# Dividing the closing stages of four graph layers between VectorE and GpSimd

## The chip, the cores and the metric

The kernel runs on one core of one Trainium2 chip. The metric is the device time of one execution, in microseconds; lower is better. Engines are called by their names: TensorE (PE in the profile), VectorE (DVE), ScalarE (ACT), GpSimd (POOL), SyncE (SP, which here only issues transfers).

## The reference

A residual network of four pairs of layers over 3125 nodes with 256 features and 50000 edges. Each pair is a graph layer and a feed-forward layer; both are added to x. The graph layers of L0, L1 and L2 are attention over the edges with 8 heads; L2 applies two of them, one behind the other, with every node as a neighbour of its own. L3's takes the edges' features in too. Cut to what the change touches:

```python
x = x + _L0_gnn_ref(_layernorm(x), ...)       # relu(sum_edges(alpha * h[src]) + bias)
x = x + _L0_ffn_ref(...)
x = x + _L1_gnn_ref(_layernorm(x), ...)       # sum_edges(alpha * h[src])
x = x + _L1_ffn_ref(...)
x = x + _L2_gnn_ref(_layernorm(x), ...)       # gat_conv(gat_conv(x) + b1) + b2, with own loops
x = x + _L2_ffn_ref(...)
x = x + _L3_gnn_ref(_layernorm(x), ...)       # sum_edges(alpha * (v[src] + e)) + x @ Ws + bs
x = x + _L3_ffn_ref(...)
# alpha = e_exp / (segment_sum(e_exp, dst)[dst] + eps)
```

The division by the sum of a node's weights is not done for each edge: weighted rows and weights are summed for each node, and the quotient is taken once per node and head, in the stages that this change is about.

## The kernel before

The nodes lie in 25 tiles (NT) of 128 partitions, so x is a buffer of 128 x 25 x 256 values. One program runs on five engines, each with its own queue of instructions; they are ordered by semaphores that are written out by hand, and a barrier of all engines stands at the end of every block (`nc.Block()`).

A graph layer is worked off in three steps: the nodes' projections, a loop over the edges (`gat_edges`, or for L3 `edge_values`, `segment_softmax` and `aggregate_values`), and a closing stage. The edge loop leaves, for every node, the sum of weighted rows and of weights in `acc`: for each of the 8 heads 32 sums and behind them the sum of weights (`HC` = 33 values a head, `HW` = 264 a row). L3's loop leaves two such buffers, `accs`, with 256 sums and the 8 weights behind them. In L3's loop (`aggregate_values`, line 1271) VectorE weighs 3 and GpSimd 5 of each 8 steps' rows.

The closing stages are `finish_gat` (L0, L1, L2a, L2b; the last two are the two attentions of L2) and `finish_edges` (L3). All their large instructions are on VectorE and go over the 25 tiles at once; each waits for the one before it (`Chain.link` waits for the instruction's own semaphore; `note` only counts, and `settle` waits for all that were noted):

- L0: quotient `r` (two small instructions), product of sums and quotient into `res` (line 1414), plus bias (1437), maximum with 0 and addition to x in one instruction (1439).
- L1: `r`, product (1414), addition to x (1443). No bias.
- L2a: ten small instructions on the coefficients `share` with an exponential on ScalarE among them, product (1428), wait for the nodes' own rows `own_h`, which SyncE loads from the stage's start (1391), their product (1431), sum of the two (1434), plus bias into `mid` (1437).
- L2b: the same, but the bias is added to x by GpSimd, over all 25 tiles, as soon as it has landed (1403), and the result is added to x at the end (1443).
- L3: sum of the two buffers (1365), `r`, the product in eight instructions, one a head (1370), addition to x (1372).

Of the kernel before, what the change touches and what calls it, by code (L numbers as in the profile page):

```python
# [11 lines left out]
ALU = mybir.AluOpType  # L12
# [3 lines left out]
P = 128  # L16
N_NODES = 3125
D = 256
# [1336 lines left out]

def finish_edges(nc, K, name, accs, eps):
    acc = accs[0]
    with Phase(nc, name) as ph:
        r = ph.sb("r", [P, NT, HEADS])
        dv = ph.sem("dv")  # L1360
        with nc.Block() as block:
            @block.vector
            def _(dve):
                ch = Chain(dve, dv)
                ch.link(nc.vector.tensor_tensor(acc[:, 0:NT, :], acc[:, 0:NT, :], accs[1][:, 0:NT, :], ALU.add))
                ch.link(nc.vector.tensor_scalar(r[:], acc[:, 0:NT, D:D + HEADS], eps, None, ALU.add))
                ch.link(nc.vector.reciprocal(r[:], r[:]))
                for h in range(HEADS):
                    part = acc[:, 0:NT, h * C:(h + 1) * C]
                    ch.note(nc.vector.tensor_tensor(part, part, bcast(r[:, :, h], C), ALU.mult))  # L1370
                ch.settle()
                ch.link(nc.vector.tensor_tensor(K.x[:], K.x[:], acc[:, 0:NT, 0:D], ALU.add))


def finish_gat(nc, K, name, acc, eps, bias, out, relu=False, add=True, own_rows=None, own=None):


    with Phase(nc, name) as ph:
# [5 lines left out]
        dv, bias_in, own_in, biased, to_exp, exp_made = (ph.sem(s) for s in ("dv", "bias_in", "own_in", "biased", "to_exp", "exp_made"))  # L1384
        with nc.Block() as block:
# [13 lines left out]
            if bias is not None and add and not relu:  # L1399
                @block.gpsimd  # L1400
                def _(pool):
                    pool.wait_ge(bias_in, 16)
                    nc.gpsimd.tensor_tensor(out[:], out[:], b[:].unsqueeze(1).to_broadcast([P, NT, D]), ALU.add).then_inc(biased, 1)

            @block.vector
            def _(dve):
                ch = Chain(dve, dv)
                by_head = acc[:, 0:NT, 0:HW].rearrange("p t (h c) -> p t h c", c=HC)
                den = by_head[:, :, :, C]
                flat = res[:, :, 0:D]  # L1410
                if own_rows is None:
                    ch.link(nc.vector.tensor_scalar(r[:], den, eps, None, ALU.add))
                    ch.link(nc.vector.reciprocal(r[:], r[:]))
                    ch.link(nc.vector.tensor_tensor(flat.rearrange("p t (h c) -> p t h c", c=C), by_head[:, :, :, 0:C], bcast(r[:], C), ALU.mult))
                else:
# [12 lines left out]
                    ch.note(nc.vector.tensor_tensor(flat.rearrange("p t (h c) -> p t h c", c=C), by_head[:, :, :, 0:C], bcast(share[:, 0], C), ALU.mult))  # L1428
                    dve.wait_ge(own_in, 16)
                    mine = own_h[:].rearrange("p t (h c) -> p t h c", c=HC)[:, :, :, 0:C]  # L1430
                    ch.note(nc.vector.tensor_tensor(mine, mine, bcast(share[:, 1], C), ALU.mult))
                    ch.settle()
                    by_row = flat.rearrange("p t (h c) -> p t h c", c=C)
                    ch.link(nc.vector.tensor_tensor(by_row, by_row, mine, ALU.add))
                if bias is not None and (relu or not add):
                    dve.wait_ge(bias_in, 16)
                    ch.link(nc.vector.tensor_tensor(flat if relu else out[:], flat, b[:].unsqueeze(1).to_broadcast([P, NT, D]), ALU.add))
                if relu:
                    ch.link(nc.vector.scalar_tensor_tensor(out[:], flat, 0.0, out[:], ALU.max, ALU.add))
                elif add:  # L1440
                    if bias is not None:
                        dve.wait_ge(biased, 1)
                    ch.link(nc.vector.tensor_tensor(out[:], out[:], flat, ALU.add))
# [1735 lines left out]
```

## Time and profile before

| what | value |
|---|---|
| three runs | 7659.45, 7660.56, 7709.65 us |
| median of the runs | 7660.56 us |
| the profiled execution | 7682.47 us, of which the span is 7680.6 us |
| mean granted clock of TensorE in it | 0.786 of full speed |

The span goes from the first to the last instruction; the time has 1.9 us around it. All rows of the profile come from the one profiled execution, which took 21.9 us longer than the median.

### The profile page before, as it was taken

To read this page: it belongs to the slowest core of one execution; us is meant where nothing else is said; L and a number is where in the kernel's file an instruction comes from. 1 tells how busy PE (TensorE), PEld (TensorE's weight loads), DVE (VectorE), ACT (ScalarE), POOL (GpSimd) and SP (SyncE) were. 2 spreads that over 40 slices of the span, in tenths; PEclk is the share of its full clock that TensorE was granted. 3 is DMA by queue.
4 is the path that set the end of the run, shared out by engine and by line. 5 is a ranking of instruction groups with operands and counts; after the bars stand their busy time and mean duration, and the time that the engine had idled before them with its cause. 6 is when DMAs were issued, how large, how long until landed. Compare 5 with 4: busy or idle time off the path is not lost. (4 is left out here: it accounts for less than half of the span.)

```text
span 7680.6 us, 80247 instructions
## 1 busy us (share of the span) xinstructions
PE 4970.6 (65%) x19379; PEld 3455.8 (45%) x19380; DVE 3923.9 (51%) x8363; ACT 2371.1 (31%) x5731; POOL 2887.3 (38%) x2918
## 2 busy tenths in 40 slices
PE   1466657726666655666366654777789655557899
PEld 1344434524444544444244433444468533336677
DVE  4355562345555445555455565656621588778111
ACT  0233321213333223333233332444422122246333
POOL 1544413334443024443344433555400277633000
PEclk9677768857777877777677775888889766678899
DMA  4444414334443023434344331111100499954100
GB/s 111 126 124 125 119 38 118 98 95 118 119 120 96 13 73 115 121 119 102 107 120 121 118 100 24 27 27 27 17 17 6 158 378 388 329 154 139 17 12 21
DMA packets 563282, 817.74 MB, mean 106 GB/s; under 512 B 108537, under 2 KB 441942, under 8 KB 562790
## 3 DMA queue, kind: packets, MB, share of 16 engines
q0 software_dynamic: 141088, 377.21, 17.9%
q1 hardware_dynamic: 418554, 425.23, 17.4%
q10 hardware_dynamic: 3312, 11.85, 0.4%
q8 instruction: 93, 1.52, 0.1%
q14 instruction: 235, 1.93, 0.1%
HBM read 656.93 MB, written 157.49 MB: 106 GB/s over the span
## 5 line engine op out<-in xcount | busy, mean ns | idle before, releaser
L774 POOL DMA_INDIRECT l_edges_stage<-l_h_rows,src_t x832 | 793.1, 953 | 879.9 <-DVE l_edges_msg L893 538.8
L1081 PE MATMUL l_edges_ps_sum<-l_edges_msg,l_edges_hot 128*128 128x264 f32 x1664 | 621.1, 519 | 357.9 <-DVE l_attn_acc L912 166.4
L2442 POOL DMA_INDIRECT l_edge_kv<-l_kv_rows,src_t x416 | 469.6, 1129 | 702.1 <-POOLq L2350 557.4
L2857 POOL DMA_INDIRECT l_gate_edges_srow<-l_gate_src_rows,l_gate_edges_idx x512 | 484.6, 947 | 424.2 <-DVE l_gate_edges_val L2914 190.8
L1081 PEld LDWEIGHTS l_edges_ps_sum<-l_edges_msg,l_edges_hot 128*128 128x128 f32 x1664 | 369.6, 247 | 530.5 <-issue 243.6
L2993 PE MATMUL l_gate_edges_ps<-l_gate_edges_wide,l_gate_edges_hot_lo 128*128 128x500 f32 x1024 | 509.7, 657 | 117.6 <-ACT l_gate_edges_hot_lo L2950 93.2
L774 POOL DMA_INDIRECT l2a_edges_stage<-l2a_h_rows,src_t x416 | 395.8, 952 | 440.8 <-DVE l2a_edges_msg L893 270.0
L774 POOL DMA_INDIRECT l2b_edges_stage<-l2b_h_rows,src_t x416 | 397.3, 955 | 431.0 <-DVE l2b_edges_msg L893 263.0
L2495 PE MATMUL l_edge_ps_q<-l_q_q,l_edge_hot 128*128 x832 | 348.5, 592 | 294.4 <-issue 215.8
L1081 PE MATMUL l2a_edges_ps_sum<-l2a_edges_msg,l2a_edges_hot 128*128 128x272 f32 x832 | 311.4, 519 | 182.3 <-issue 77.1
L1081 PE MATMUL l2b_edges_ps_sum<-l2b_edges_msg,l2b_edges_hot 128*128 128x272 f32 x832 | 312.6, 519 | 167.4 <-issue 87.9
L2495 PEld LDWEIGHTS l_edge_ps_q<-l_q_q,l_edge_hot 128*128 128x128 f32 x832 | 236.4, 297 | 406.5 <-issue 359.0
L912 DVE TENSOR_TENSOR l_attn_acc<-l_attn_acc,l_edges_ps_sum 128x264 f32 x832 | 350.4, 421 | 83.8 <-DVE l_attn_acc L912 33.4
L2993 PEld LDWEIGHTS l_gate_edges_ps<-l_gate_edges_wide,l_gate_edges_hot_lo 128*128 128x128 f32 x1024 | 216.2, 217 | 370.9 <-issue 226.7
L2621 DVE SCALAR_TENSOR_TENSOR x<-l_experts_psb,l3f_g,x 128x256 f32<-128x256 f32 x200 | 96.8, 484 | 436.2 <-PE l_experts_psb L2652 436.2
L2919 DVE TENSOR_TENSOR l_gate_edges_wide<-l_gate_edges_hot_hi,l_gate_edges_val 128x500 f32<-128x500 f32 x512 | 305.6, 669 | 2.2
L1081 PEld LDWEIGHTS l2a_edges_ps_sum<-l2a_edges_msg,l2a_edges_hot 128*128 128x128 f32 x832 | 182.8, 244 | 269.5 <-issue 133.6
L2685 ACT ACTIVATE l_experts_hT<-l_experts_psa,l_experts_sc_pair 128x320 f32<-128x320 f32 x320 | 195.6, 611 | 336.7 <-PE l_experts_psa L2643 316.8
L1081 PEld LDWEIGHTS l2b_edges_ps_sum<-l2b_edges_msg,l2b_edges_hot 128*128 128x128 f32 x832 | 180.5, 243 | 260.1 <-issue 153.4
L2948 ACT ACTIVATE l_gate_edges_hot_lo<-col,l_gate_edges_nlo 128x128 f32<-128x128 f32 x512 | 156.6, 389 | 439.9 <-DMA l_edges_rel_b<-rel_rows 216.1
L985 ACT COPY l_edges_e_s<-l_edges_ps_e 128x512 f32<-128x512 f32 x96 | 56.3, 586 | 715.8 <-remote 531.2
L893 DVE TENSOR_TENSOR l_edges_msg<-l_edges_stage,l_edges_ps_p 128x1056 f32<-128x1056 f32 x208 | 259.5, 1247 | 19.2 <-issue 19.2
(775 smaller groups left out, 11048.2 us busy)
## 6 DMA issues: line engine op xcount, KB each, us to landing
l_edge_e<-e_rows SPq DMA_DIRECT2D x416, 128.0 KB
l_val_rows<-l_edge_vj SPq DMA_DIRECT2D x104, 512.0 KB
l_agg_stage<-l_val_rows SPq DMA_DIRECT2D x52, 1024.0 KB, 5.6
l_edges_rel_b<-rel_rows SPq DMA_DIRECT2D x52, 512.0 KB
l_edges_ea<-in_edge_attr SPq DMA_DIRECT2D x48, 512.0 KB
e_rows<-l_edges_e_s SPq DMA_DIRECT2D x48, 512.0 KB, 5.6
l_experts_w<-in_L_ffn_w SPq DMA_DIRECT2D x32, 512.0 KB, 5.0
l_gate_edges_lo_b<-l_gate_edges_lo_rows SPq DMA_DIRECT2D x64, 256.0 KB
```

What stands on the lines that cost most here:

```text
L774: nc.gpsimd.indirect_dma_start(out=stage[:, c % SL, u, :], out_offset=None, in_=h_rows, in_offset=bass.IndirectOffsetOnAxis(ap=K.src_t[:, ...
L893: nc.vector.tensor_tensor(msg[:, g % 2, :, 0:HW].rearrange("p u (h c) -> p u h c", c=HC), stage[:, i % SL, g * GR:(g + 1) * GR, 0:HW].rear ...
L912: nc.vector.tensor_tensor(to, to, ps_sum[u][:], ALU.add).then_inc(added, 1)
L1081: nc.tensor.matmul(ps_sum[u][:], hot[:, g, u, :], msg[:, g % 2, u, :], start=True, stop=True).then_inc(summed, 1)
L2442: nc.gpsimd.indirect_dma_start(out=kv[:, m, u, :], out_offset=None, in_=kv_rows, in_offset=bass.IndirectOffsetOnAxis(ap=K.src_t[:, n * EB ...
L2495: last = nc.tensor.matmul(ps_q[2 * s + u // 2][:, u % 2, :], hot[:, s, u * P:(u + 1) * P], q[:, bass.ds(ids[n % 4 * EB + u], 1), :].rearra ...
L2621: nc.vector.scalar_tensor_tensor(acc[:, tile, :], psb[(v * GT + t) % 2][:], gates[:, tile, bass.ds(j * 2 + v // NG, 1)], acc[:, tile, :], ...
L2685: nc.scalar.activation(hT[l][:, v % 2, f, half * HALF:half * HALF + cols], psa[n % NA][:, 0:cols], ACT.Relu, bias=sc_pair[:, 1, l, v // NG ...
L2857: nc.gpsimd.indirect_dma_start(out=srow[:, n % 4, u, :], out_offset=None, in_=src_rows, in_offset=bass.IndirectOffsetOnAxis(ap=idx[:, n * ...
L2919: nc.vector.tensor_tensor(wide[:, s, u], bcast(hot_hi[:, n % 3, u, :], GV), val[s][:, u, :].unsqueeze(1).to_broadcast([P, NT, GV]), ALU.mu ...
L2948: nc.scalar.activation(hot_lo[:, s, u, :], K.col[:], ACT.Abs, bias=nlo[:, n * GB + u:n * GB + u + 1]).then_inc(near_lo, 1)
L2993: nc.tensor.matmul(flat, hot_lo[:, n % 2, u, :], wide[:, n % 2, u].rearrange("p t f -> p (t f)"), start=False, stop=False).then_inc(summed, 1)
```

## The change

Each closing stage is divided by tiles: VectorE works on tiles 0 to 15 (`NEAR_TILES`), GpSimd on tiles 16 to 24 (`FAR_TILES`), each in a chain of its own with the same operations. VectorE computes the quotient or the coefficients for all tiles and then raises `inv_made`, for which GpSimd waits. The order inside a stage changes in these points:

- L0's fused maximum-and-addition becomes two instructions on either engine.
- L2's first product now stands behind the wait for the own rows, on both engines.
- L2b's bias is added to x by either engine for its own tiles, ahead of the first product (`ahead`): by GpSimd before it waits for `inv_made`, by VectorE after it has raised it.
- L3's two buffers are added for the weights alone first; the quotient follows; then the sums, the product in one instruction in place of eight, and the addition to x. GpSimd adds its sums without waiting for the quotient.

```diff
--- before.py
+++ after.py
@@ -1353,23 +1353,44 @@
                         nc.tensor.matmul(ps[u][:], hot[:, n % 2, u, :], msg[:, n % 2, u, :], start=True, stop=True).then_inc(summed, 1)
 
 
+NEAR_TILES, FAR_TILES = slice(0, 16), slice(16, NT)
+
+
+def tiles_of(ts):
+    return ts.stop - ts.start
+
+
 def finish_edges(nc, K, name, accs, eps):
     acc = accs[0]
     with Phase(nc, name) as ph:
         r = ph.sb("r", [P, NT, HEADS])
-        dv = ph.sem("dv")
+        dv, inv_made, far = (ph.sem(s) for s in ("dv", "inv_made", "far"))
+
+        def rows(eng, ch, ts):
+            ch.link(eng.tensor_tensor(acc[:, ts, 0:D], acc[:, ts, 0:D], accs[1][:, ts, 0:D], ALU.add))
+
+        def scale_and_add(eng, ch, ts):
+            part = acc[:, ts, 0:D].rearrange("p t (h c) -> p t h c", c=C)
+            ch.link(eng.tensor_tensor(part, part, bcast(r[:, ts, :], C), ALU.mult))
+            ch.link(eng.tensor_tensor(K.x[:, ts, :], K.x[:, ts, :], acc[:, ts, 0:D], ALU.add))
+
         with nc.Block() as block:
             @block.vector
             def _(dve):
                 ch = Chain(dve, dv)
-                ch.link(nc.vector.tensor_tensor(acc[:, 0:NT, :], acc[:, 0:NT, :], accs[1][:, 0:NT, :], ALU.add))
-                ch.link(nc.vector.tensor_scalar(r[:], acc[:, 0:NT, D:D + HEADS], eps, None, ALU.add))
+                ch.link(nc.vector.tensor_tensor(r[:], acc[:, 0:NT, D:D + HEADS], accs[1][:, 0:NT, D:D + HEADS], ALU.add))
+                ch.link(nc.vector.tensor_scalar(r[:], r[:], eps, None, ALU.add))
                 ch.link(nc.vector.reciprocal(r[:], r[:]))
-                for h in range(HEADS):
-                    part = acc[:, 0:NT, h * C:(h + 1) * C]
-                    ch.note(nc.vector.tensor_tensor(part, part, bcast(r[:, :, h], C), ALU.mult))
-                ch.settle()
-                ch.link(nc.vector.tensor_tensor(K.x[:], K.x[:], acc[:, 0:NT, 0:D], ALU.add))
+                dve.sem_inc(inv_made, 1)
+                rows(nc.vector, ch, NEAR_TILES)
+                scale_and_add(nc.vector, ch, NEAR_TILES)
+
+            @block.gpsimd
+            def _(pool):
+                ch = Chain(pool, far)
+                rows(nc.gpsimd, ch, FAR_TILES)
+                pool.wait_ge(inv_made, 1)
+                scale_and_add(nc.gpsimd, ch, FAR_TILES)
 
 
 def finish_gat(nc, K, name, acc, eps, bias, out, relu=False, add=True, own_rows=None, own=None):
@@ -1381,7 +1402,36 @@
         res = ph.sb("res", [P, NT, D])
         own_h = ph.sb("own_h", [P, NT, HW]) if own_rows is not None else None
         share = ph.sb("share", [P, 2, NT, HEADS]) if own_rows is not None else None
-        dv, bias_in, own_in, biased, to_exp, exp_made = (ph.sem(s) for s in ("dv", "bias_in", "own_in", "biased", "to_exp", "exp_made"))
+        dv, bias_in, own_in, to_exp, exp_made, inv_made, far = (ph.sem(s) for s in ("dv", "bias_in", "own_in", "to_exp", "exp_made", "inv_made", "far"))
+        by_head = acc[:, 0:NT, 0:HW].rearrange("p t (h c) -> p t h c", c=HC)
+        den = by_head[:, :, :, C]
+        by_row = res[:].rearrange("p t (h c) -> p t h c", c=C)
+        mine = own_h[:].rearrange("p t (h c) -> p t h c", c=HC)[:, :, :, 0:C] if own_rows is not None else None
+
+        def add_bias(eng, ch, to, frm, ts):
+            ch.link(eng.tensor_tensor(to[:, ts, :], frm[:, ts, :], b[:].unsqueeze(1).to_broadcast([P, tiles_of(ts), D]), ALU.add))
+
+        def ahead(eng, waiter, ch, ts):
+            if bias is not None and add and not relu:
+                waiter.wait_ge(bias_in, 16)
+                add_bias(eng, ch, out, out, ts)
+
+        def finish(eng, waiter, ch, ts):
+            if own_rows is None:
+                ch.link(eng.tensor_tensor(by_row[:, ts], by_head[:, ts, :, 0:C], bcast(r[:, ts, :], C), ALU.mult))
+            else:
+                waiter.wait_ge(own_in, 16)
+                ch.note(eng.tensor_tensor(by_row[:, ts], by_head[:, ts, :, 0:C], bcast(share[:, 0, ts, :], C), ALU.mult))
+                ch.link(eng.tensor_tensor(mine[:, ts], mine[:, ts], bcast(share[:, 1, ts, :], C), ALU.mult))
+                ch.link(eng.tensor_tensor(by_row[:, ts], by_row[:, ts], mine[:, ts], ALU.add))
+            if bias is not None and (relu or not add):
+                waiter.wait_ge(bias_in, 16)
+                add_bias(eng, ch, res if relu else out, res, ts)
+            if relu:
+                ch.link(eng.tensor_scalar(res[:, ts, :], res[:, ts, :], 0.0, None, ALU.max))
+            if add:
+                ch.link(eng.tensor_tensor(out[:, ts, :], out[:, ts, :], res[:, ts, :], ALU.add))
+
         with nc.Block() as block:
             if bias is not None:
                 @block.sync
@@ -1396,22 +1446,19 @@
                     act.wait_ge(to_exp, 1)
                     nc.scalar.activation(share[:], share[:], ACT.Exp).then_inc(exp_made, 1)
 
-            if bias is not None and add and not relu:
-                @block.gpsimd
-                def _(pool):
-                    pool.wait_ge(bias_in, 16)
-                    nc.gpsimd.tensor_tensor(out[:], out[:], b[:].unsqueeze(1).to_broadcast([P, NT, D]), ALU.add).then_inc(biased, 1)
+            @block.gpsimd
+            def _(pool):
+                ch = Chain(pool, far)
+                ahead(nc.gpsimd, pool, ch, FAR_TILES)
+                pool.wait_ge(inv_made, 1)
+                finish(nc.gpsimd, pool, ch, FAR_TILES)
 
             @block.vector
             def _(dve):
                 ch = Chain(dve, dv)
-                by_head = acc[:, 0:NT, 0:HW].rearrange("p t (h c) -> p t h c", c=HC)
-                den = by_head[:, :, :, C]
-                flat = res[:, :, 0:D]
                 if own_rows is None:
                     ch.link(nc.vector.tensor_scalar(r[:], den, eps, None, ALU.add))
                     ch.link(nc.vector.reciprocal(r[:], r[:]))
-                    ch.link(nc.vector.tensor_tensor(flat.rearrange("p t (h c) -> p t h c", c=C), by_head[:, :, :, 0:C], bcast(r[:], C), ALU.mult))
                 else:
                     ch.link(nc.vector.tensor_scalar(r[:], den, 0.0, NEG, ALU.is_equal, ALU.mult))
                     ch.link(nc.vector.tensor_tensor(r[:], r[:], acc[:, 0:NT, HW:HW + HEADS], ALU.add))
@@ -1425,22 +1472,9 @@
                     ch.note(nc.vector.tensor_tensor(share[:, 0], share[:, 0], r[:], ALU.mult))
                     ch.note(nc.vector.tensor_tensor(share[:, 1], share[:, 1], r[:], ALU.mult))
                     ch.settle()
-                    ch.note(nc.vector.tensor_tensor(flat.rearrange("p t (h c) -> p t h c", c=C), by_head[:, :, :, 0:C], bcast(share[:, 0], C), ALU.mult))
-                    dve.wait_ge(own_in, 16)
-                    mine = own_h[:].rearrange("p t (h c) -> p t h c", c=HC)[:, :, :, 0:C]
-                    ch.note(nc.vector.tensor_tensor(mine, mine, bcast(share[:, 1], C), ALU.mult))
-                    ch.settle()
-                    by_row = flat.rearrange("p t (h c) -> p t h c", c=C)
-                    ch.link(nc.vector.tensor_tensor(by_row, by_row, mine, ALU.add))
-                if bias is not None and (relu or not add):
-                    dve.wait_ge(bias_in, 16)
-                    ch.link(nc.vector.tensor_tensor(flat if relu else out[:], flat, b[:].unsqueeze(1).to_broadcast([P, NT, D]), ALU.add))
-                if relu:
-                    ch.link(nc.vector.scalar_tensor_tensor(out[:], flat, 0.0, out[:], ALU.max, ALU.add))
-                elif add:
-                    if bias is not None:
-                        dve.wait_ge(biased, 1)
-                    ch.link(nc.vector.tensor_tensor(out[:], out[:], flat, ALU.add))
+                dve.sem_inc(inv_made, 1)
+                ahead(nc.vector, dve, ch, NEAR_TILES)
+                finish(nc.vector, dve, ch, NEAR_TILES)
 
 
 class Heads:
```

## Rows read from the trace of the kernel before

**Rows 1.** The profile's page: span, and busy time of each engine (share, instructions).

```profile
span 7680.6 us, 80247 instructions
...
PE 4970.6 (65%) x19379; PEld 3455.8 (45%) x19380; DVE 3923.9 (51%) x8363; ACT 2371.1 (31%) x5731; POOL 2887.3 (38%) x2918
```

**Rows 2.** Windows over the five closing stages: length and busy time of each engine, summed.

```profile
sum 146.10, PE 0.00 PEld 0.00 DVE 137.27 ACT 1.18 POOL 13.65; mean PE 0.00 PEld 0.00 DVE 27.45 ACT 0.24 POOL 2.73
```

**Rows 3.** Timeline, closing of L0: start, duration, engine, line, operation, tiles, elements.

```profile
1040.63 6.82 DVE L1414 TENSOR_TENSOR l_fin_res<-l_attn_acc,l_fin_r 128x6400 f32<-128x6400 f32 x1
1047.49 6.82 DVE L1437 TENSOR_TENSOR l_fin_res<-l_fin_res,l_fin_b 128x6400 f32<-128x6400 f32 x1
1054.35 6.82 DVE L1439 SCALAR_TENSOR_TENSOR x<-l_fin_res,x 128x6400 f32<-128x6400 f32 x1
```

**Rows 4.** Timeline, closing of L1.

```profile
2500.36 6.83 DVE L1414 TENSOR_TENSOR l_fin_res<-l_attn_acc,l_fin_r 128x6400 f32<-128x6400 f32 x1
2507.22 6.83 DVE L1443 TENSOR_TENSOR x<-x,l_fin_res 128x6400 f32<-128x6400 f32 x1
```

**Rows 5.** Timeline, closing of L2a; in brackets idle time before it and its releaser.

```profile
3671.99 6.82 DVE L1428 TENSOR_TENSOR l2a_fin_res<-l2a_sums_acc,l2a_fin_share 128x6400 f32<-128x6400 f32 x1
3680.47 6.82 DVE L1431 TENSOR_TENSOR l2a_fin_own_h<-l2a_fin_own_h,l2a_fin_share 128x6400 f32<-128x6400 f32 x1 [1.66 <-DMA l2a_fin_own_h<-l2a_h_rows]
...
3694.19 6.82 DVE L1437 TENSOR_TENSOR l2a_sums_mid<-l2a_fin_res,l2a_fin_b 128x6400 f32<-128x6400 f32 x1
```

**Rows 6.** Timeline, closing of L2b.

```profile
4596.30 13.65 POOL L1403 TENSOR_TENSOR x<-x,l2b_fin_b 128x6400 f32<-128x6400 f32 x1 [65.64 <-DMA l2b_fin_b<-in_L_gnn_b]
4597.31 12.86 DVE L1425 TENSOR_TENSOR l2b_fin_share<-l2b_fin_share,l2b_fin_r 128x200 f32<-128x200 f32 x1
...
4630.94 6.82 DVE L1443 TENSOR_TENSOR x<-x,l2b_fin_res 128x6400 f32<-128x6400 f32 x1
```

**Rows 7.** Timeline, closing of L3.

```profile
7032.38 7.03 DVE L1365 TENSOR_TENSOR l_attn_acc<-l_attn_acc 128x6600 f32<-128x6600 f32 x1 [0.32 <-PEq L1283]
...
7039.85 1.40 DVE L1367 RECIPROCAL l_fin_r<-l_fin_r 128x200 f32<-128x200 f32 x1
...
7048.62 6.83 DVE L1372 TENSOR_TENSOR x<-x,l_attn_acc 128x6400 f32<-128x6400 f32 x1
```

**Rows 8.** Line 1271, the split product ahead of L3's closing: count, ns min/median/max.

```profile
L1271 POOL TENSOR_TENSOR l_agg_msg<-l_agg_stage,l_attn_L x52: 2344/2347/4161, 6816.6 to 7022.9; 128x1280 f32<-128x1280 f32 x52
L1271 DVE TENSOR_TENSOR l_agg_msg<-l_agg_stage,l_attn_L x52: 895/958/2679, 6817.7 to 7025.7; 128x768 f32<-128x768 f32 x52
```

**Rows 9.** Timeline of that product's loop, three moments.

```profile
6824.16 2.34 POOL L1271 TENSOR_TENSOR l_agg_msg<-l_agg_stage,l_attn_L 128x1280 f32<-128x1280 f32 x1 [0.40 <-PE l_agg_ps L1353]
6824.64 2.68 DVE L1271 TENSOR_TENSOR l_agg_msg<-l_agg_stage,l_attn_L 128x768 f32<-128x768 f32 x1
...
6831.69 2.80 DVE L1311 TENSOR_TENSOR l_attn_acc<-l_attn_acc,l_agg_ps 128x264 f32 x8
6831.75 2.35 POOL L1271 TENSOR_TENSOR l_agg_msg<-l_agg_stage,l_attn_L 128x1280 f32<-128x1280 f32 x1 [1.69 <-PE l_agg_ps L1353]
...
6904.10 0.96 DVE L1271 TENSOR_TENSOR l_agg_msg<-l_agg_stage,l_attn_L 128x768 f32<-128x768 f32 x1 [1.12 <-PE l_agg_ps L1353]
...
6904.69 2.58 POOL L1271 TENSOR_TENSOR l_agg_msg<-l_agg_stage,l_attn_L 128x1280 f32<-128x1280 f32 x1 [1.24 <-PE l_agg_ps L1353]
```

**Rows 10.** Tile of the own rows in L2b: the load's issue, and its landing.

```profile
L1391 SPq DMA_DIRECT2D l2b_fin_own_h<-l2b_h_rows x1: 428/428/428, 4592.6 to 4592.6; - x1
...
DMA to landing us min/median/max: 13.4/13.4/13.4
```

**Rows 11.** GpSimd's copies by shape: count, busy us, mean ns, idle before.

```profile
L1204 POOL COPY l_soft_ft<-l_attn_L 128x512 f32<-128x512 f32 x6 | 3.4, 610 | 28.1 <-POOLq L2434 28.1
...
L1204 POOL COPY l_soft_ft<-l_attn_L 128x256 f32<-128x256 f32 x1 | 0.4, 398 | 0.0
```

**Rows 12.** VectorE's operations by shape in L3: one scalar operation on one operand.

```profile
L1222 DVE TENSOR_SCALAR l_soft_mask_f<-l_soft_mask_f 128x3328 f32<-128x3328 f32 x1 | 1.9, 1893 | 0.0
```

## The prediction

> **What bounds the kernel now.** The page comes first [rows 1]: no engine is busy for more than 65% of the 7680.6 us, because the layers follow each other and each has its own limit. An average over the span therefore says nothing about this change; the five closing stages have to be read by themselves. The view by windows, set to those five stretches [rows 2], gives 146.1 us in all, 1.9% of the span, with VectorE busy for 137.27 us of it, TensorE not at all and GpSimd for 13.65 us. A closing stage is a chain on VectorE between two barriers: the edge loop ends before it, the next layer's normalisation starts after it, so a microsecond added to the chain or taken from it appears one for one in the span. That caps the question from the start: even if the five stages cost nothing, the kernel would gain 1.9%.
>
> The timeline of each stage shows the pieces. L0: three passes of 6.82 us from 1040.63 to 1061.17, so 20.54 us [rows 3]. L1: two passes, 2500.36 to 2514.05, 13.69 us [rows 4]. First attention of L2 ("l2a"): four passes from 3671.99 to 3701.01, 29.02 us, with 1.66 us in which VectorE waits for the load of the nodes' own rows [rows 5]. Edge layer L3: 7032.38 to 7055.45, 23.07 us [rows 7]. A 6.82 us pass is one instruction over 25 tiles, 6400 elements in each partition, 1.07 ns an element: VectorE does its work at a steady pace, and half of it on a second engine would be worth having.
>
> The second attention of L2 ("l2b") is the stage to look at longest [rows 6]. There GpSimd already works beside VectorE: its bias addition runs from 4596.30 to 4609.95. In the middle of it, at 4597.31, VectorE starts a product of only 200 elements, and it takes 12.86 us. By VectorE's pace (0.958 us for 768 elements [rows 8] and 6.82 us for 6400 make 1.04 ns an element, so 0.37 us for 200) 12.5 us of that are not work. It ends when GpSimd ends. Nothing in the program orders the two; both read two operands from the on-chip buffer.
>
> **Is that one accident?** The loop before the L3 stage splits one product between the same engines, so I looked for moments when their instructions meet [rows 9]. At 6824.16 GpSimd starts and needs 2.34 us; VectorE starts its product at 6824.64 and takes 2.68 us, against a median of 0.958 [rows 8]. GpSimd had 1.86 us to go, VectorE was 1.73 us longer. The other way round: VectorE starts at 6904.10 for 0.96 us, GpSimd at 6904.69; 0.37 us are left to VectorE, and GpSimd takes 2.58 where its median is 2.347 [rows 8], 0.23 us longer. So whichever comes second waits for the first to finish, in both directions, except for about 0.14 us of its own start that is hidden. The control is in the same loop: at 6831.69 VectorE adds results from PSUM to one buffer operand, eight times in 2.80 us, while GpSimd's product runs from 6831.75 for its usual 2.35. With one operand from the buffer neither is held. Every large instruction that the change splits, but one, has two buffer operands on both engines.
>
> **The change, part by part.** Prices first. VectorE over 16 tiles, 4096 elements: 0.958 + 3328 x 1.0416 ns = 4.42 us. GpSimd over 9 tiles, 2304 elements: a product with one value per head, the form of the loop's product [rows 8], 2.347 x 2304/1280 = 4.22 us; an addition, nearest to the bias addition [rows 6], 13.65 x 9/25 = 4.91 us. If instructions alternate, a pair costs its sum less two hidden starts of 0.14: 8.36 us a product, 9.05 us an addition, in place of 6.86 us for the whole pass on VectorE alone. They do alternate: when VectorE finishes pass k, GpSimd already stands at its own pass k and goes; VectorE's pass k+1 comes some 0.04 us later (the gap between two passes in rows 3) and waits.
>
> L0: the fused maximum-and-add is taken apart, so there are four passes: product, bias, maximum, addition. The maximum has one buffer operand, and no row of before shows such an instruction beside GpSimd. VectorE's part: 1.893 us for 3328 elements [rows 12] gives 2.33. GpSimd's part, nearest its copies [rows 11], (610 - 398)/256 = 0.83 ns an element, 398 + 2048 x 0.83 = 2.1 us; the ends are nothing at all (both hidden beside the neighbouring passes) and 9.05 (an addition pair). I take 2.33 + 2.1 - 0.28 = 4.1, since both rows are of that kind. 8.36 + 9.05 + 4.1 + 9.05 = 30.6 against 20.54: **+10.1 us**.
>
> The Trainium skill's page "SBUF — State Buffer", section "Who interferes with whom", says that a VectorE instruction of the scalar kind can use the second port pair, which is GpSimd's only one, and then is held too. By that rule the maximum belongs in the alternation as I have it; without it L0's sum would be 2.3 us less. Rows 9 agree with the rule's main part for two operands.
>
> L1: product and addition, 17.4 against 13.69: **+3.7**.
>
> L2a: beside the split, a wait moves. Before, the first product ran while the own rows were still loading; in the new order both engines wait for that load ahead of their first product. The load set VectorE free at 3680.47, the coefficients are ready at 3671.99, so 8.48 us that were covered but for 1.66 are now bare [rows 5]. Behind the wait on either engine stands the whole rest of the stage. Then two products and two additions, 16.7 + 18.1 = 34.8. 8.48 + 34.8 = 43.3 against 29.02: **+14.3**.
>
> L2b: GpSimd's bias addition shrinks to 9 tiles and ends at 4596.30 + 4.91 = 4601.2. The small product is released then, 8.7 us earlier than before, a real gain; with its fellow VectorE is at 4601.8, its own bias pass of 4.42 takes it to 4606.2. The own rows, issued at 4592.6, land 13.4 us later [rows 10], at 4606.0, so here the moved wait is covered. Then again 34.8: 4641.0 against 4637.8 before: **+3.3**. The gain of the shorter hold is eaten.
>
> L3: the addition of the two accumulators, the product (eight instructions become one; 7.3 us before, from the reciprocal's end to the next pass [rows 7]), the addition to x: 9.05 + 8.36 + 9.05 = 26.5. GpSimd needs no wait for its first pass. If VectorE's small addition of the denominators goes first, that costs 0.4 more and the rest (a second one of that size and the 1.40 us reciprocal [rows 7]) is hidden behind GpSimd; if GpSimd goes first, all 2.2 us are added. 26.8 to 28.6 (26.5 and 0.4, or 26.5 and 2.2 less a hidden start), middle 27.7 against 23.07: **+4.6**.
>
> The handing over of the coefficients is one semaphore; GpSimd hears of it while VectorE is in its first pass. Barriers stand where they stood, and the loads of the next stage are issued behind them as before. TensorE is idle in all five stages [rows 2], so what follows begins no differently.
>
> Sum: 10.1 + 3.7 + 14.3 + 3.3 + 4.6 = **+36 us**. Bounds: with GpSimd's additions at the rate of its products (nine of 0.69 us), VectorE's maximum not held (2.3) and L3's lower end, +27; with the products at the rate of the additions (seven of 0.69), the maximum at 9.05 and L3's upper end, +47. The profiled execution took 7682.47 us, so by its own time 7718. It lies 22 us above the median of the runs, 7660.56; two of these are within 1.2 us of each other and the third is at 7709.65. On the median: **7697 us**.
>
> The Trainium skill's "GPSIMD Engine Reference", section 3.1, gives 4497 ns for an addition of 2048 elements; an estimate from that is 5.06 us for 9 tiles whatever the form, and the sum would be some 7 us larger. The rows of this kernel show a product at a lower price, and I stay with them.
>
> **Rivals.** *Both engines run side by side*, faster than before. Each stage then costs its longer chain: L0 16.1, L1 9.1, L2a 8.48 + 18.3 = 26.7, L2b ends at 4606.0 + 18.3 = 4624.3, L3 2.2 + 13.3 = 15.5; against before -4.4, -4.6, -2.3, -13.5, -7.6, together -32 us, 7628. The control pair of rows 9 speaks for it and shows that the engines are able to; the two held pairs there and the 12.86 us of rows 6 speak against. It decides at one point: whether VectorE's second operand from the buffer keeps GpSimd out. Eight in a hundred.
>
> *Half held*: the hold may cover only a part of an instruction where the access patterns differ (the product reads rows of 33, the coefficients repeat 32 times), so half of the difference between +36 and -32 remains: +2, 7662. All held rows show the whole of the rest waited for; seven in a hundred.
>
> *GpSimd's first instruction starts late*: its first product in the loop took 4161 ns against 2347 [rows 8], 1.8 us more. If it falls on the path in all five stages: 9 us on top, 7706. In four stages VectorE's first pass or an earlier GpSimd pass would hide it; ten in a hundred.
>
> **How the numbers follow.** Alternation as summed has 75 in a hundred, and gives 7697. The range takes in its bounds, 7688 to 7708, and the late start; downward it reaches toward the half-held case, to 7672, and upward to 7735, as one of the three runs of before lay 49 us high. About 1% (77 us) is what a measurement of this kernel can tell from no change. None of the cases comes to that; only runs like the high one on top of +36 would go past it. Faster by over 1%: 1 in a hundred; slower by over 1%: 7; within: 92. By sign, slower has some 85 in a hundred.
>
> **What the profile after would show.** In each of the five stages VectorE's 16-tile passes would last, from start to end, about 4.4 us plus what is left of a GpSimd pass, 8 to 9 us, and GpSimd's likewise; the stage lengths near 30.6, 17.4, 43.3, and 27.7 us; the bare wait of 8 us for the own rows in L2a. VectorE passes of 4.4 us and GpSimd passes of 4.2 to 4.9 us lying over each other would prove the alternation wrong, and with it the sign. GpSimd passes much longer than 4.9 us beside idle VectorE would make the prices wrong, not the mechanism.

## The result, and the profile after

The changed kernel is slower: median 7726.64 us of 16 runs (7708.38 to 7751.67) against 7677.39 of 16 runs of the kernel before (7658.03 to 7709.65). The ratio is 1.0059, 95% interval 1.0045 to 1.0073; of 7677 us that is 45 us, 35 to 56. The forecast was +36, its bounds +27 to +47, and in time 7697 us in a range of 7672 to 7735. The measured median lies in that range, 30 us above 7697; 17 of the 30 belong to the kernel before, whose median was 7660.56 over the three runs that the forecast stood on and is 7677.39 over 16.

Windows over the same five stages of the changed kernel, from VectorE's first instruction of a stage to its first of the next (start, end and length; busy time of TensorE's products and weight loads, VectorE, ScalarE and GpSimd, with counts; granted clock; transfers):

```profile
1032.10:1069.30 37.20, 0.00 (x0) 0.00 (x0) 36.36 (x7) 0.04 (x1) 30.20 (x4) 0.52 0.01 4
2496.00:2516.30 20.30, 0.00 (x0) 0.00 (x0) 19.23 (x4) 0.32 (x1) 13.16 (x2) 0.55 0.00 0
3669.70:3719.10 49.40, 0.07 (x1) 0.10 (x2) 34.42 (x15) 0.54 (x1) 34.33 (x5) 0.52 0.22 71
4620.50:4671.10 50.60, 0.00 (x0) 0.00 (x0) 47.47 (x15) 0.55 (x2) 35.35 (x5) 0.51 0.22 70
7055.50:7085.00 29.50, 0.00 (x0) 0.00 (x0) 28.64 (x6) 0.00 (x0) 22.12 (x3) 0.55 0.00 0
sum 187.00, PE 0.07 PEld 0.10 DVE 166.12 ACT 1.45 POOL 135.16; mean PE 0.01 PEld 0.02 DVE 33.22 ACT 0.29 POOL 27.03
```

Beside [rows 2]: 187.0 us instead of 146.1. GpSimd's busy time rises from 13.65 to 135.16 us, and VectorE's, though it has a third fewer elements in every pass, rises from 137.27 to 166.12. Two busy engines and a longer stage: busy time here contains waiting. Stage by stage, measured the same way in both traces:

| stage | before, us | after, us | change | forecast |
|---|---|---|---|---|
| L0 | 22.9 | 37.2 | +14.3 | +10.1 |
| L1 | 16.3 | 20.3 | +4.0 | +3.7 |
| L2a | 35.7 | 49.3 | +13.6 | +14.3 |
| L2b | 47.5 | 50.6 | +3.1 | +3.3 |
| L3 | 23.6 | 29.5 | +5.9 | +4.6 |
| sum | 146.1 | 186.9 | +40.8 | +36.0 |

The stages account for 40.8 of the 45 us, which lies inside the interval. The two spans differ by 29.6 us only (7680.6 and 7710.2): what lies between the stages was 11 us shorter on balance in the second execution, single stretches from 10.1 us shorter to 11.2 longer, with the same instructions in them.

The alternation is plainest in L0 (timeline: start, duration, engine, line):

```profile
1034.00 4.07 POOL L1421 TENSOR_TENSOR l_fin_res<-l_attn_acc,l_fin_r 128x2304 f32<-128x2304 f32 x1 [56.38 <-DVEq L1475]
1034.01 8.34 DVE L1421 TENSOR_TENSOR l_fin_res<-l_attn_acc,l_fin_r 128x4096 f32<-128x4096 f32 x1 [0.15 <-DVE l_fin_r L1461]
1038.15 9.09 POOL L1412 TENSOR_TENSOR l_fin_res<-l_fin_res,l_fin_b 128x2304 f32<-128x2304 f32 x1
1042.38 9.14 DVE L1412 TENSOR_TENSOR l_fin_res<-l_fin_res,l_fin_b 128x4096 f32<-128x4096 f32 x1
1047.34 10.09 POOL L1431 TENSOR_SCALAR l_fin_res<-l_fin_res 128x2304 f32<-128x2304 f32 x1
1051.56 8.02 DVE L1431 TENSOR_SCALAR l_fin_res<-l_fin_res 128x4096 f32<-128x4096 f32 x1
1057.51 6.95 POOL L1433 TENSOR_TENSOR x<-x,l_fin_res 128x2304 f32<-128x2304 f32 x1
1059.61 9.13 DVE L1433 TENSOR_TENSOR x<-x,l_fin_res 128x4096 f32<-128x4096 f32 x1
```

GpSimd's product has the buffer first, 4.07 us. VectorE's, begun 0.01 us later, "takes" 8.34: it stands until 1038.07 and then needs 4.28, its 4.42 less the hidden start. GpSimd's bias pass, begun at 1038.15, stands until VectorE ends at 1042.35, and so on: VectorE's 9.14 us from 1042.38 are 4.86 of standing until GpSimd ends at 1047.24 and 4.28 of work. A product pair takes 8.3 us and an addition pair 9.1, forecast 8.36 and 9.05. The maximum at 1047.34 is the exception in size: GpSimd waits until 1051.52 and then needs 5.9 us, to 1057.43.

L2a, the moved wait, answering to [rows 5]:

```profile
3675.10 0.36 DVE L1473 TENSOR_TENSOR l2a_fin_share<-l2a_fin_share,l2a_fin_r 128x200 f32<-128x200 f32 x1
3684.01 4.43 DVE L1424 TENSOR_TENSOR l2a_fin_res<-l2a_sums_acc,l2a_fin_share 128x4096 f32<-128x4096 f32 x1 [8.56 <-DMA l2a_fin_own_h<-l2a_h_rows]
3684.13 8.24 POOL L1424 TENSOR_TENSOR l2a_fin_res<-l2a_sums_acc,l2a_fin_share 128x2304 f32<-128x2304 f32 x1 [69.26 <-DMA l2a_fin_own_h<-l2a_h_rows]
3688.36 8.29 DVE L1425 TENSOR_TENSOR l2a_fin_own_h<-l2a_fin_own_h,l2a_fin_share 128x4096 f32<-128x4096 f32 x1
```

The coefficients are ready at 3675.46 and nothing starts before 3684.01, 8.56 us of bare wait (forecast 8.48). L2b, answering to [rows 6]:

```profile
4624.66 5.03 POOL L1412 TENSOR_TENSOR x<-x,l2b_fin_b 128x2304 f32<-128x2304 f32 x1 [65.48 <-DMA l2b_fin_b<-in_L_gnn_b]
4625.61 4.31 DVE L1472 TENSOR_TENSOR l2b_fin_share<-l2b_fin_share,l2b_fin_r 128x200 f32<-128x200 f32 x1
...
4630.35 4.42 DVE L1412 TENSOR_TENSOR x<-x,l2b_fin_b 128x4096 f32<-128x4096 f32 x1 [0.15 <-DVE l2b_fin_share L1473]
4634.37 4.33 POOL L1424 TENSOR_TENSOR l2b_fin_res<-l_attn_acc,l2b_fin_share 128x2304 f32<-128x2304 f32 x1 [4.68 <-DMA l2b_fin_own_h<-l2b_h_rows]
```

GpSimd's bias pass of 9 tiles takes 5.03 us alone; the small product, held by it, 4.31 us in place of 12.86; VectorE's own bias pass, with GpSimd waiting for the own rows, runs in 4.42 and ends 0.4 us after GpSimd has gone on with them. L3, answering to [rows 7]: GpSimd's addition and VectorE's small one start together, and GpSimd has the buffer.

```profile
7055.56 5.03 POOL L1370 TENSOR_TENSOR l_attn_acc<-l_attn_acc 128x2304 f32<-128x2304 f32 x1 [7.30 <-ACTq L1377]
7055.57 5.24 DVE L1381 TENSOR_TENSOR l_fin_r<-l_attn_acc 128x200 f32<-128x200 f32 x1 [0.32 <-PEq L1283]
```

### The profile page after: what moved, and what is told of

Its sections match the earlier page's. It is cut to its first block and busy times, and to the rows that moved or that the text cites. A ratio compares the mean times of both kernels' runs of the same rounds, so it can differ in the third digit from the quotient of the medians.

```text
span 7710.2 us, 80275 instructions
## 1 busy us (share of the span) xinstructions
PE 4947.6 (64%) x19379; PEld 3434.7 (45%) x19380; DVE 3951.3 (51%) x8359; ACT 2371.5 (31%) x5731; POOL 3028.0 (39%) x2935
## 5 line engine op out<-in xcount | busy, mean ns | idle before, releaser
L959 ACT ACTIVATE l_edges_hot<-col,nrel_t 128x128 f32<-128x128 f32 x832 | 264.2, 389 | 0.0
```

Of the source, the lines that this page charges most:

```text
L959: ins = nc.scalar.activation(hot[:, g, u, :], K.col[:], ACT.Abs, bias=K.nrel_t[:, bass.ds(t, 1)])
```

## The experiments

The theory: a VectorE instruction with two operands in the on-chip buffer and a GpSimd instruction that reads the buffer exclude each other for the whole instruction, so dividing a pass adds GpSimd's price to it. First rival: any two engines that work on the buffer together slow each other (mutual slowing). Second: the loss comes from the rearrangement, the moved wait and the extra pass. The next three kernels part theory and first rival.

The kernels of the writer, of the wait put back, of the four tiles and of the one instruction again were executed once each, for their traces: 7677.45, 7718.97, 7712.15 and 7703.61 us, and the kernel before beside them 7701.85. These single times decide nothing; the stages in the traces are read instead.

**Coefficients in PSUM.** VectorE's second operand is moved out of the on-chip buffer into PSUM, the memory that TensorE's products are written to in this kernel; the small copies that this takes (0.37 to 0.58 us each) are all that is added (cut):

```diff
+        cp = ph.psum("cp", [P, NT, HEADS] if own_rows is None else [P, 2, NT, HEADS])
+        bp = ph.psum("bp", [P, D])
...
                 dve.sem_inc(inv_made, 1)
+                ch.link(nc.vector.tensor_copy(cp[:], r[:] if own_rows is None else share[:]))
...
+            if eng is nc.vector:
+                ch.link(eng.tensor_copy(bp[:], b[:]))
```

VectorE's products and bias passes read `cp` and `bp`, GpSimd's `share` (or `r`) and `b` as before; L3 likewise.

> The change, with VectorE's copies of the coefficients and of the bias laid in PSUM, so that its products and bias passes have one operand in the on-chip buffer; GpSimd's instructions and the division of tiles stay. Exclusion (a VectorE instruction with two buffer operands and a reading GpSimd instruction never run together): those VectorE passes fall from 8 to 9 us to about 4.45, GpSimd's beside them stay at 4.1 to 4.9, while additions of two buffers still alternate; L0 about 26.4 us from its first pass (34.7 in the changed kernel), L1 13.5 (17.5), L2a 31 (43.3), the whole some 36 us below the changed kernel, ratio to before 1.001. Mutual slowing (two engines that work on the buffer at once slow each other, whatever the operands): the passes stay at 8 us or more, ratio to before 1.006. Rearrangement (the moved wait and the extra pass are the loss): ratio stays 1.006 too.

The same kernel (`psum_coef`) later, in twelve runs:

> The kernel psum_coef once more, unchanged, with more rounds. Its five closing stages took 150.2 us in the trace, 4.1 more than before, and yet four runs gave a ratio of 1.0066, with the excess in stretches whose instructions are the same in both kernels. If that excess belongs to the hour in which these runs fell, the ratio is now near 1.0005, the sum of the stages; if it belongs to the kernel, it is again 1.004 or more.

L0 in the second of the two (timeline):

```profile
1024.90 4.07 POOL L1429 TENSOR_TENSOR l_fin_res<-l_attn_acc,l_fin_r 128x2304 f32<-128x2304 f32 x1 [61.73 <-DVEq L1483]
...
1025.32 4.42 DVE L1429 TENSOR_TENSOR l_fin_res<-l_attn_acc,l_fin_cp 128x4096 f32<-128x4096 f32 x1
1029.05 5.07 POOL L1419 TENSOR_TENSOR l_fin_res<-l_fin_res,l_fin_b 128x2304 f32<-128x2304 f32 x1
...
1030.23 4.42 DVE L1419 TENSOR_TENSOR l_fin_res<-l_fin_res,l_fin_bp 128x4096 f32<-128x4096 f32 x1
1034.21 6.05 POOL L1439 TENSOR_SCALAR l_fin_res<-l_fin_res 128x2304 f32<-128x2304 f32 x1
1034.69 7.72 DVE L1439 TENSOR_SCALAR l_fin_res<-l_fin_res 128x4096 f32<-128x4096 f32 x1
1040.35 6.95 POOL L1441 TENSOR_TENSOR x<-x,l_fin_res 128x2304 f32<-128x2304 f32 x1
1042.45 9.13 DVE L1441 TENSOR_TENSOR x<-x,l_fin_res 128x4096 f32<-128x4096 f32 x1
```

VectorE's product and bias pass take 4.42 us each with GpSimd at work beside them, and GpSimd's 4.07 and 5.07. The passes with both kinds of operands stand in one stage: at 1034.69 VectorE's maximum, one buffer operand and none in PSUM, is held until GpSimd's maximum is through (7.72 us; alone some 2.3, an estimate between the 1.89 us of [rows 12] for 3328 elements and 3.49 for 6400, shown below), and the additions to x alternate as before. All ten VectorE passes with an operand in PSUM, over the five stages, took 4.41 to 4.42 us. L0 has 29.2 us, L1 16.2, L2a 36.8, all five 149.9. The 26.4, 13.5 and 31 that were expected count from the first pass; with what stood ahead of the passes and behind them before (2.4, 2.7 and 6.7 us) they are 28.8, 16.2 and 37.7. That part came as the theory has it, and mutual slowing is excluded.

The whole time did not come as expected. Four runs gave 1.0066 (1.0040 to 1.0093), twelve later ones 1.0034 (1.0019 to 1.0050), between the two values named; the later interval takes in 1.004 and leaves out 1.0005, which the stages' +3.8 us make. By it some 11 to 34 us lie elsewhere, in instructions that are the same in both kernels. One trace can't show where: from the end of L2a's closing to the start of L2b's, with the same instructions in every kernel, it is 901.5 us in the trace of the changed kernel and 861.4 in that of all tiles on VectorE. What causes this excess is open.

**The coefficients of L2 in PSUM, in the kernel before.** The division is not made at all; GpSimd keeps its bias addition over 25 tiles (cut; VectorE's two large products then read `cp`):

```diff
-                    ch.link(nc.vector.reciprocal(r[:], r[:]))
-                    ch.note(nc.vector.tensor_tensor(share[:, 0], share[:, 0], r[:], ALU.mult))
-                    ch.note(nc.vector.tensor_tensor(share[:, 1], share[:, 1], r[:], ALU.mult))
+                    ch.link(nc.vector.reciprocal(rp[:], r[:]))
+                    ch.note(nc.vector.tensor_tensor(cp[:, 0], share[:, 0], rp[:], ALU.mult))
+                    ch.note(nc.vector.tensor_tensor(cp[:, 1], share[:, 1], rp[:], ALU.mult))
```

> The kernel before, with the reciprocal and the coefficients of both L2 closings written to PSUM, nothing else. Exclusion: in L2b the small product takes 0.4 us in place of 12.86 and the first large product 6.8 us in the middle of GpSimd's bias addition, which stays at 13.65; the stage ends 10.9 us earlier, ratio 0.9986. Mutual slowing: the bias addition or the product stretch by some 5 us or more, and the stage gains under 6 us. That the long product was a matter of waiting for the barrier or for a load: 12.86 us stay.

```profile
4534.53 13.72 POOL L1405 TENSOR_TENSOR x<-x,l2b_fin_b 128x6400 f32<-128x6400 f32 x1 [58.82 <-DMA l2b_fin_b<-in_L_gnn_b]
4535.62 0.37 DVE L1427 TENSOR_TENSOR l2b_fin_cp<-l2b_fin_share,l2b_fin_rp 128x200 f32<-128x200 f32 x1
...
4536.30 6.82 DVE L1430 TENSOR_TENSOR l2b_fin_res<-l_attn_acc,l2b_fin_cp 128x6400 f32<-128x6400 f32 x1
```

The product that took 12.86 us takes 0.37, and the first large one 6.82 in the middle of GpSimd's 13.72. L2b falls from 47.5 to 36.3 us, 11.3 less (expected 10.9). The ratio, 0.9991 (0.9972 to 1.0010), allows that and does not show it; the stage does.

**A writer beside VectorE.** In the kernel before, GpSimd's bias addition becomes three fills of a spare buffer, which write that buffer and read nothing; the result lacks the bias (cut):

```diff
-                    nc.gpsimd.tensor_tensor(out[:], out[:], b[:].unsqueeze(1).to_broadcast([P, NT, D]), ALU.add).then_inc(biased, 1)
+                    filling = Chain(pool, filled)
+                    for n in range(3):
+                        filling.link(nc.gpsimd.memset(spare[:], 0.0))
+                    pool.sem_inc(biased, 1)
```

> The kernel before, with L2b's bias addition on GpSimd replaced by three fills of an unused buffer (about 5.4 us each), which write and read nothing; so the bias of the second attention is left out of the result. Exclusion by reading: the small product takes 0.4 us, the products 6.82 beside the fills, the stage ends about 10 us earlier. Exclusion by any access of GpSimd: the small product or the first large one lasts until a fill ends, 5 to 16 us longer.

```profile
4594.05 16.41 POOL L1407 MEMSET l2b_fin_spare<- 128x6400 f32 x3 [66.28 <-DMA l2b_fin_b<-in_L_gnn_b]
4594.85 0.37 DVE L1430 TENSOR_TENSOR l2b_fin_share<-l2b_fin_share,l2b_fin_r 128x200 f32<-128x200 f32 x1
...
4595.52 6.82 DVE L1433 TENSOR_TENSOR l2b_fin_res<-l_attn_acc,l2b_fin_share 128x6400 f32<-128x6400 f32 x1
```

Both VectorE products have two buffer operands and run at their own pace through 16.41 us of fills; the stage has 36.5 us. GpSimd's writing holds neither; by this and the rows before it is its reading that does.

The next four measure what the rearrangement and the single prices contribute.

**All tiles on VectorE**, in the order of the changed kernel:

```diff
-NEAR_TILES, FAR_TILES = slice(0, 16), slice(16, NT)
+NEAR_TILES = slice(0, NT)
```

and both GpSimd blocks left out.

> The change with all 25 tiles on VectorE and nothing on GpSimd; the new order, the moved wait and the separate maximum stay. Exclusion: no hold is left; passes 6.82 us, maximum 3.6; L0 24.2 us, L1 13.7, L2a 35.9, L2b 4 us shorter than before since no bias addition holds VectorE, L3 0.5 shorter; together +6 us against before, ratio 1.001. Rearrangement: most of the loss stays, ratio 1.004 to 1.006. Mutual slowing: as exclusion, 1.001.

Ratio 1.0008 (0.9989 to 1.0026). The stages: 26.6, 16.5, 41.8, 43.3, 23.3, together 151.5 us, +5.4 against before. So of the 40.8 us the rearrangement makes 5.4 and the division 35.4; the second rival falls as the main cause. The 5.4 are a balance: L0 +3.6, L2a +6.1, and L2b -4.2, since no bias addition on GpSimd holds the small product any more. In L2a the new order makes nearly half of the loss of 13.6. L0's maximum over 25 tiles (count, ns min/median/max):

```profile
L1425 DVE TENSOR_SCALAR l_fin_res<-l_fin_res x1: 3493/3493/3493, 1053.1 to 1053.1; 128x6400 f32<-128x6400 f32 x1
```

**The wait put back** behind the first product:

```diff
-                waiter.wait_ge(own_in, 16)
                 ch.note(eng.tensor_tensor(by_row[:, ts], by_head[:, ts, :, 0:C], bcast(share[:, 0, ts, :], C), ALU.mult))
+                waiter.wait_ge(own_in, 16)
```

> The change with the wait for the own rows put back behind the first product. Exclusion: in L2a the first pair of products (8.3 us) runs while the rows are loading, so the stage is 8.3 us shorter and every pass keeps its 8 to 9 us; L2b within 1 us of the changed kernel. Rearrangement: more than half of the stage's loss of 14 us goes, and passes are near 4.5 us.

L2a has 40.9 us, 8.4 less than in the changed kernel, and L2b 50.9 (50.6). The first product pair has taken the place of the bare wait, at the price of a pair:

```profile
L1423 POOL TENSOR_TENSOR l2a_fin_res<-l2a_sums_acc,l2a_fin_share x1: 4067/4067/4067, 3700.2 to 3700.2; 128x2304 f32<-128x2304 f32 x1
L1423 DVE TENSOR_TENSOR l2a_fin_res<-l2a_sums_acc,l2a_fin_share x1: 8334/8334/8334, 3700.2 to 3700.2; 128x4096 f32<-128x4096 f32 x1
```

**Four tiles on GpSimd**: `slice(0, 21), slice(21, NT)`.

> The change with 21 tiles on VectorE and 4 on GpSimd. Exclusion: a pair costs VectorE's 5.76 us plus GpSimd's 1.8 to 2.2 less 0.28, so 7.3 to 7.7 us; L0 28 us, L1 15.0, L2a 38.5, against 34.7, 17.5 and 43.3 with 9 tiles: each tile on GpSimd costs about 0.25 us a pass more than it takes from VectorE. Running side by side or slowing in part: the pass is near 5.8 to 6.5 us, and L1 below its 13.7 of before.

L1, timeline:

```profile
2509.77 1.91 POOL L1421 TENSOR_TENSOR l_fin_res<-l_attn_acc,l_fin_r 128x1024 f32<-128x1024 f32 x1 [61.57 <-DVEq L1475]
2509.78 7.51 DVE L1421 TENSOR_TENSOR l_fin_res<-l_attn_acc,l_fin_r 128x5376 f32<-128x5376 f32 x1 [0.15 <-DVE l_fin_r L1461]
2511.76 7.73 POOL L1433 TENSOR_TENSOR x<-x,l_fin_res 128x1024 f32<-128x1024 f32 x1
2517.32 7.78 DVE L1433 TENSOR_TENSOR x<-x,l_fin_res 128x5376 f32<-128x5376 f32 x1
```

From 2509.77 to 2525.10 the two passes take 15.3 us, with 9 tiles 17.5 (2497.96 to 2515.48), without any 13.7 [rows 4]. The loss is 0.2 us for each tile and pass with 4 tiles as with 9 (expected 0.25), so at neither share does the division pay; shares below 4 tiles were not run, and on this line none of them pays. L0 has 29.5 us (about 27 from the first pass; expected 28), L2a 45.0 (38.3 of it passes and wait; expected 38.5).

L0's maximum is the one divided pass in these traces that does not alternate in this way:

```profile
1063.48 10.12 POOL L1431 TENSOR_SCALAR l_fin_res<-l_fin_res 128x1024 f32<-128x1024 f32 x1
1069.03 3.68 DVE L1431 TENSOR_SCALAR l_fin_res<-l_fin_res 128x5376 f32<-128x5376 f32 x1
1072.74 5.76 DVE L1433 TENSOR_TENSOR x<-x,l_fin_res 128x5376 f32<-128x5376 f32 x1
```

GpSimd's maximum stands until VectorE's bias pass ends at 1068.99 and ends at 1073.59. VectorE's, begun in between, takes 3.68 us (alone some 3.0, estimated as above) and ends 0.9 us before GpSimd's; VectorE's addition, with two buffer operands, then runs at its own 5.76 us beside the rest of it. At GpSimd's 2.6 ns an element (6.05 us for 2304) the two maximums in turn would take 5.4 us; they take 4.6. So neither waited here for the whole of the other. Why is open.

**L0's maximum and addition as one instruction again**, on VectorE over 25 tiles (cut):

```diff
-                ch.link(eng.tensor_scalar(res[:, ts, :], res[:, ts, :], 0.0, None, ALU.max))
-            if add:
+                if eng is nc.vector:
+                    dve_waits_far(waiter)        # waiter.wait_ge(far, 2)
+                    ch.link(eng.scalar_tensor_tensor(out[:], res[:], 0.0, out[:], ALU.max, ALU.add))
+            elif add:
```

> The change with L0's maximum and addition as one VectorE instruction over all 25 tiles again, behind GpSimd's bias pass; the rest of the change stays. Exclusion with a dear maximum on GpSimd (5.9 us for 9 tiles): L0 falls from 34.7 us to 24.3, of which 8.2 are the pair of maximums. If the pair cost the 4.1 us of the prediction, L0 would fall by only 6.3.

L0 falls from 37.2 to 26.9 us, 10.4 less, as a pair of maximums that costs 8 us has it, and not 6.3.

**A better division.** Products and bias passes are divided with VectorE's coefficients in PSUM; passes with two large buffer operands stay on VectorE for all tiles, with GpSimd through before them. The core of it:

```diff
+                first(nc.vector, ch, near, cp[:, 0] if loops else rp)
+                if bias is not None and not whole:
+                    dve.wait_ge(bias_in, 16)
+                    ch.link(nc.vector.tensor_copy(bp[:], b[:]))
+                    add_bias(nc.vector, ch, res, near, bp)
+                if loops:
+                    dve.wait_ge(own_in, 16)
+                    own_part(nc.vector, ch, near, cp[:, 1])
+                dve.wait_ge(far, 1 + (bias is not None and not whole) + (loops and not whole))
```

`near` is 16 tiles, in L2b (`whole`) all 25, with GpSimd adding the bias to x beside them.

> A new division: products and bias passes are split 16 to 9 with VectorE's coefficients and bias in PSUM, additions of two buffers stay on VectorE alone for all 25 tiles, L0's maximum and addition stay one instruction, L2a's bias is added while the own rows are loading, L2b keeps the whole bias addition on GpSimd beside VectorE's products with coefficients in PSUM. Exclusion: against before L0 -4.6, L1 -2.3, L2a -8.5, L2b -10.9, L3 -2.5, together -29 us, ratio 0.996. Mutual slowing: the split passes gain nothing and the copies cost 2 us, ratio 1.000 or above.

The same kernel (`best`) later, in twelve more runs:

> The kernel best once more, unchanged. Its closing stages took 118.9 us against 146.1 before, which by itself gives 0.9965; the twelve runs gave 0.9984 with an interval of 0.9968 to 0.9999. If the stages are all that differs, the ratio comes out between 0.995 and 0.998; if something behind them takes the gain back, at 0.999 or above.

Stages 19.1, 14.5, 27.7, 36.4, 21.2, together 118.9 us, 27.2 less than before (expected 29). The first runs gave 0.9984 (0.9968 to 0.9999), the second 0.9961 (0.9938 to 0.9985); the stages by themselves make 0.9965, which the second interval takes in and the first just leaves out. Both lie below 1, so this kernel is faster than the one before, by 0.2 to 0.4%, and the changed one, at 1.0059, is not. L0's instructions; the products of L1, of the same line, are in the first two rows (count, ns min/median/max, start):

```profile
L1415 POOL TENSOR_TENSOR l_fin_res<-l_attn_acc,l_fin_r x2: 4066/4070/4075, 1039.8 to 2471.0; 128x2304 f32<-128x2304 f32 x2
L1415 DVE TENSOR_TENSOR l_fin_res<-l_attn_acc,l_fin_rp x2: 4420/4420/4420, 1040.2 to 2471.4; 128x4096 f32<-128x4096 f32 x2
L1421 POOL TENSOR_TENSOR l_fin_res<-l_fin_res,l_fin_b x1: 5074/5074/5074, 1044.0 to 1044.0; 128x2304 f32<-128x2304 f32 x1
L1421 DVE TENSOR_TENSOR l_fin_res<-l_fin_res,l_fin_bp x1: 4420/4420/4420, 1045.2 to 1045.2; 128x4096 f32<-128x4096 f32 x1
L1491 DVE SCALAR_TENSOR_TENSOR x<-l_fin_res,x x1: 6824/6824/6824, 1049.6 to 1049.6; 128x6400 f32<-128x6400 f32 x1
```

## Why the prediction came out as it did

The direction and the mechanism held and the time lies in the range; of the terms some were off.

- *What comes second waits for the whole of the first.* Held, in all five stages, and the PSUM kernels show what decides for products and bias passes: VectorE's second operand in the buffer. The one pass that did not show it is the maximum with four tiles on GpSimd. The three moments of [rows 9] and the 12.86 us of [rows 6] were enough to see it beforehand.
- *Prices.* VectorE's 4.42 us exact. GpSimd's product 4.07 (forecast 4.22), its addition of the bias or to x 5.03 (4.91), while the sum of the two products in L2 took 4.63 where nothing held it (`psum_coef`). Seven products below the forecast and most of nine additions above it nearly cancel, and that is luck. The Trainium skill's "GPSIMD Engine Reference", section 3.1, led to an estimate of 5.06; the trace agrees for the addition and not for the product, where 4.07 was measured.
- *L0's maximum: the term that was mis-sized.* "GpSimd's part, nearest its copies, 2.1 us": it takes 5.9 to 6.05, more than an addition with two operands, and the pair 8.1 in place of 4.1. That is 4.0 of L0's error of 4.2 (+14.3 against +10.1). Every trace shows the 9 tiles' maximum with VectorE's standing beside it, so its price alone is not shown. The copies of [rows 11] were the wrong neighbour, though the upper bound, an addition pair of 9.05, held it. That VectorE's maximum is held too was in the sum and is shown: 8.02 us at 1051.56, alone some 2.3. The rule of the Trainium skill's page "SBUF — State Buffer", section "Who interferes with whom", by which a scalar-kind instruction can be held too, agrees with this trace (8.02 us); with four tiles on GpSimd the hold was 0.7 us only.
- *Who goes first.* "GpSimd hears of it while VectorE is in its first pass" was wrong: VectorE stands idle for 0.15 us as it raises the semaphore, and GpSimd begins 0.01 us ahead in L0 and L1. The sum does not depend on it, but the last to finish is then VectorE.
- *L3.* I took the middle between both orders of the first additions. GpSimd went first, and the stage is at the upper end, +5.9 for +5.5.
- *The moved wait.* Held: 8.56 us bare in L2a, covered in L2b. Putting it back is worth 8.4.
- *Rivals.* Side by side: excluded for two buffer operands, and real with one in PSUM. Half held: no pass of the changed kernel showed it; the maximum with four tiles did. A late first instruction of GpSimd: none, its first product took 4.07 in L0 and L1.
- *What a measurement can tell.* The prediction took about 1% for it; with 16 runs of each kernel the interval is 0.3% wide, and the 0.6% measured are clear of no change.

## What to carry to other kernels

Before dividing an elementwise pass between VectorE and GpSimd, look where their instructions already meet in the trace, and count VectorE's operands in the on-chip buffer: with two, the division adds GpSimd's time to the pass, with 4 tiles of 25 as with 9. A maximum with a constant, one operand in the buffer, was held as well. Put the small second operand (coefficients, a bias) into PSUM and the same division runs side by side; leave passes with two large operands to one engine. And price each operation on GpSimd from a row of that very operation, not from a copy.

## What the runs showed of the hardware

- A maximum with a constant over 2304 elements takes GpSimd 6.05 us, 2.6 ns an element, with VectorE's maximum standing beside it; an addition of the bias or to x takes 5.03, a product with one value for 32 elements 4.07.
- VectorE's maximum with a constant, one operand in the buffer, stands until GpSimd's is through: 8.02 us in the changed kernel, some 2.3 alone. With 1024 elements on GpSimd the two overlapped in part.
- VectorE's reading its second operand from PSUM costs nothing: 4.42 us for 4096 elements either way.
- Fills by GpSimd, 16.41 us of them, do not hold VectorE's instructions with two buffer operands.
